# The convolution's taps as ScalarE products and VectorE sums, dealt by projection ticks

**Profile.** How to read it: one execution, slowest core, us unless ns; L and a number is a source line. 1 busy time by engine, 2 the same in 40 slices (tenths; PEclk the granted TensorE clock), 3 DMA queues, 4 the chain that set the end, 5 groups by cost and what they waited for, 6 DMA issues and landing times. The chain is left out here.

```text
span 1090.9 us, 17671 instructions; the slowest of 8 cores (1061.9 to 1090.9 us)
## 1 busy us (share of the span) xinstructions
PE 887.7 (81%) x6084; PEld 757.9 (69%) x6084; DVE 684.3 (63%) x2258; ACT 300.0 (27%) x807; POOL 545.7 (50%) x932
## 2 busy tenths in 40 slices
PE   4873588877898899779789997599998997478897
PEld 4762587776788788578678885388677886256683
DVE  1760867867586787768788988636635568314221
ACT  2341223323142333224233422113232232012210
POOL 3340866757465566757576757607626557000000
PEclk9996678985797898679889885568899898589899
DMA  6853465573557676374956631741242123239000
GB/s 180 243 164 86 145 119 75 158 149 64 137 119 193 99 216 147 97 162 125 180 135 164 172 75 38 198 129 32 72 105 54 44 50 105 93 116 331 9 1 19
DMA packets 48616, 130.89 MB, mean 120 GB/s; under 512 B 13648, under 2 KB 15888, under 8 KB 46864
## 3 DMA queue, kind: packets, MB, share of 16 engines
q1 hardware_dynamic: 45552, 126.61, 46.9%
q10 hardware_dynamic: 2976, 3.16, 0.9%
HBM read 127.60 MB, written 2.36 MB: 119 GB/s over the span
## 5 line engine op out<-in xcount | busy, mean ns | idle before, releaser
L1292 POOL TENSOR_TENSOR gs<-gs,D 128x336 f32<-128x336 f32 (+3 forms) x128 | 129.8, 1035 | 86.1 <-DMA gs<-packed_rows 86.1
L1535 DVE TENSOR_TENSOR tmp<-gs,ec 128x240 f32<-128x240 f32 (+7 forms) x480 | 121.7, 253 | 59.4 <-POOL gs L1292 44.6
L1538 DVE TENSOR_TENSOR ec<-ec,tmp 128x240 f32<-128x240 f32 (+7 forms) x480 | 128.6, 268 | 16.5
L1216 POOL TENSOR_TENSOR D<-D,A 128x32 f32<-128x32 f32 (+6 forms) x224 | 100.3, 448 | 16.1 <-POOL gs L1292 0.4
L752 PE MATMUL qkvb<-xnT,wt 128*128 128x131 f32 x576 | 92.5, 320 | 11.2 <-DVE z L1416 8.6
L752 PEld LDWEIGHTS qkvb<-xnT,wt 128*128 128x128 f32 x576 | 86.5, 230 | 15.0 <-issue 11.7
L752 PE MATMUL ag<-xnT,wt 128*128 128x128 f32 x672 | 96.6, 296 | 0.0
L752 PE MATMUL yacc<-xnT,wt 128*128 128x131 f32 x576 | 85.4, 304 | 8.6 <-DVE z L1416 8.2
L1335 POOL TENSOR_TENSOR mL<-mL,mask 128x256 f32<-128x256 f32 (+2 forms) x48 | 30.6, 641 | 123.1 <-ACT mL L1152 123.1
L752 PEld LDWEIGHTS ag<-xnT,wt 128*128 128x128 f32 x672 | 89.9, 209 | 3.2 <-issue 0.7
L752 PEld LDWEIGHTS yacc<-xnT,wt 128*128 128x128 f32 x576 | 80.2, 216 | 12.1 <-issue 10.3
(11 more groups left out here) (224 smaller groups left out, 1701.0 us busy)
## 6 DMA issues: line engine op xcount, KB each, us to landing
wt<-in_wall SPq DMA_DIRECT2D x56, 512.0 KB, 5.8
wt<-in_wall SPq DMA_DIRECT2D x32, 768.0 KB, 6.0
gs<-packed_rows SPq DMA_DIRECT2D x32, 576.0 KB, 6.3
gs<-packed_rows SPq DMA_DIRECT2D x32, 280.0 KB, 6.2
wt<-in_wall SPq DMA_DIRECT2D x24, 256.0 KB, 5.1
Wgu<-in_wgu SPq DMA_DIRECT2D x2, 2816.0 KB, 25.1
bbc<-beta_rows SPq DMA_DIRECT2D x4, 1024.0 KB, 5.0
W<-in_w SPq DMA_DIRECT2D x3, 1024.0 KB, 11.2
```

The source lines that it names most:

```text
L1216: mul = lambda out, x0, x1: chain.link(nc.gpsimd.tensor_tensor(out, x0, x1, ALU.mult))
L1292: nc.gpsimd.tensor_tensor(g, g, view(D, N % 2 * ROWS + ROW_AT[t0], [1, n], [0, qw]), ALU.mult).then_inc(dg_ready, 1)
L1535: chain.link(tt(tm, view(gs, N % NSLOT * 2 * ROWS + QW * ROW_AT[t], [QW * ROW(t), NH], [1, wd]), view(ec, e0, [QW * CH, NH], [0, wd]), ALU ...
L1538: ins = tt(rest, rest, tm, ALU.subtract)
```

**Starting point.**

| | us |
|---|---|
| time, median of 2 runs | 1135.15 (1112.93 and 1157.36) |
| profiled execution: its own time | 1092.63 |
| its span on the slowest core | 1090.9 |
| busy in the span: TensorE matmul | 887.7 (81%) |
| TensorE weight load | 757.9 (69%) |
| VectorE | 684.3 (63%) |
| GpSimd | 545.7 (50%) |
| ScalarE | 300.0 (27%) |

**Task.**

```python
B, S, HID = (4, 512, 512)
NH, DK, DV, KW = (16, 128, 128, 4)
q = silu(_dconv_causal(x @ Wq, cqw, cqb))     # depthwise: out[t] = sum_i w[c, i] * y[t - 3 + i] + b[c]
k = silu(_dconv_causal(x @ Wk, ckw, ckb))
v = silu(_dconv_causal(x @ Wv, cvw, cvb))
k = k.reshape(b, s, NH, DK) * DK ** (-0.5)
a = jax.nn.sigmoid(x @ Wa + ba).reshape(b, s, NH, DV)
beta = jax.nn.sigmoid(x @ Wb + bb)
# the scan over tokens, for every head
err = jnp.einsum('bhvk,bhk->bhv', St, k_t) - v_t
St = a_t[..., None] * St - (b_t[..., None] * err)[..., None] * k_t[:, :, None, :]
o_t = jnp.einsum('bhvk,bhk->bhv', St, q_t)
```

**Change tried.** In the scan, ScalarE makes all four products of a head's convolution from PSUM into four tiles of SBUF, one tap in each of the ticks 6h+4 to 6h+7, the bias with the last. VectorE adds them in two operations at ticks 6h+8 and 6h+9: both pairs at once over all projections of the head, then the two sums. ScalarE's sigmoid, VectorE's keys and GpSimd's queries and values follow at ticks 6h+10, 6h+12 and 6h+13; before, all of these hung on the chunk after the convolution. TensorE may write the bank again when ScalarE has read it (`z_set`), where it waited for VectorE (`z_ready`). The first tap of a head waits until the sums of the head before are done, as the tap tiles are shared. The first slab is left as it was. The hunks left out rename the slot index and a wait in the same manner.

```diff
--- before.py
+++ after.py
@@ -89,10 +89,11 @@
 
 PIECES = 6
 CONV_AT, GATE_AT, COMBINE_AT = 6, 9, 11
+TAPS_AT, DECAY_AT, SUMS_AT, SILU_AT, KEYS_AT_TICK = 4, 6, 8, 10, 12
 MOMENTS_AT, ROOT_AT, NORMED_AT = 20, 21, 22
 TURN_AT = NH * PIECES + 5
 BETA_AT = TURN_AT + 2
-LAST_TICK = (NH - 1) * PIECES + COMBINE_AT + 3
+LAST_TICK = (NH - 1) * PIECES + KEYS_AT_TICK + 2
 
 
 TICKS_PER_CHUNK = 7
@@ -119,17 +120,6 @@
             _at = TICKS[_more, _g, _s].stop
 
 assert TICKS[True, NG - 1, ("step", 1, TICKS_PER_CHUNK - 1)].stop >= LAST_TICK
-
-
-def conv_chunk(h):
-
-    ends = [TICKS[True, n // NCK, ("step", n % NCK, CH - 1)].stop for n in range(NG * NCK)]
-    return next(n for n in range(NG * NCK) if ends[n] > h * PIECES + CONV_AT)
-
-
-HEADS_AT = {n: [h for h in range(NH) if conv_chunk(h) == n] for n in range(-1, NG * NCK)}
-GATE_STEP, KEYS_STEP, VALUES_STEP = 0, 1, 2
-assert conv_chunk(NH - 1) + 1 < 2 + (NG - 1) * NCK
 
 
 def ticks_of(g, slot, more=True):
@@ -370,7 +360,7 @@
         betaT = sb("betaT", [NH, P])
         bbc = sb("bbc", [P, NH, P])
         beta_rows = nc.dram_tensor("beta_rows", (NWIN, NH, P), F32, kind="Internal").ap()
-        z = sb("z", [P, NZ, 3, P])
+        z = sb("z", [P, 2 + TAPS, 3, P])
         Sk = sb("Sk", [P, 4, 4, DK])
         mL8 = sb("mL8", [P, 256])
         mL16 = sb("mL16", [P, 2, 256])
@@ -534,6 +524,7 @@
             last_piece = PIECES - 1 if full(w + 1) else PIECES - 2
 
             wbufs = wt if scan else wt + [view(t, 0, [KT * P, 4], [P, KT], [1, P]) for t in (EO, OG)]
+            slot_of = lambda h: (H0 + h) % (2 if scan else NZ)
             qkvbs = [qkvb[:], yacc[:]]
             ags = [ag[:]] if scan else [ag[:], work[:, 0, :]]
             NBUF, NA = len(wbufs), len(ags)
@@ -714,11 +705,18 @@
                     who, count = ring.emptied(ring.at[name])
                     pe.wait_ge(work_by[who], count)
 
+                def projected_rows_read(heads):
+
+                    if heads > NH:
+                        pe.wait_ge(z_set, heads)
+                    else:
+                        pe.wait_ge(z_ready, heads)
+
                 def normed_transposed(count, before):
 
                     pe.wait_ge(xn_ready, count)
                     if before:
-                        pe.wait_ge(z_ready, before - 1)
+                        projected_rows_read(before - 1)
                     for k in range(KT):
                         last = nc.tensor.transpose(qkvb[:, k * P:(k + 1) * P], xt[:, k * P:(k + 1) * P], ident[:])
                     last.then_inc(xT_full, 1)
@@ -738,7 +736,7 @@
                         if h == 0:
                             pe.wait_ge(betaT_ready, w + 2)
                         if H0 + h >= 2:
-                            pe.wait_ge(z_ready, H0 + h - 1)
+                            projected_rows_read(H0 + h - 1)
                     if j == 3:
                         pe.wait_ge(w_gate[h % NBUF], weights_in(h))
                         if h >= NA:
...
@@ -1021,6 +1019,27 @@
                         last = nc.scalar.activation(z[:, s, j], bank[:, j * HP + HALO:(j + 1) * HP], ACT.Identity, bias=chan_s[:, h, 12 + j:13 + j],
                                                     scale=chan_s[:, h, j * TAPS + TAPS - 1:j * TAPS + TAPS])
                     last.then_inc(z_set, 1)
+
+                def tap_products(h, tap):
+
+                    n = H0 + h
+                    bank = qkvbs[h % 2]
+                    if tap == 0:
+                        act.wait_ge(qkvb_full, n + 1)
+
+                        act.wait_ge(z_ready, n)
+                        if n == NH:
+                            act.wait_ge(heads_ready, NH)
+                            act.wait_ge(values_ready, NH)
+                    for j in convs:
+                        out, src = z[:, 2 + tap, j], bank[:, j * HP + tap:j * HP + tap + P]
+                        scale = chan_s[:, h, j * TAPS + tap:j * TAPS + tap + 1]
+                        if tap == TAPS - 1:
+                            last = nc.scalar.activation(out, src, ACT.Identity, bias=chan_s[:, h, 12 + j:13 + j], scale=scale)
+                        else:
+                            last = nc.scalar.activation(out, src, ACT.Copy, scale=scale)
+                    if tap == TAPS - 1:
+                        last.then_inc(z_set, 1)
 
                 def decay_and_gate(h):
                     act.wait_ge(ag_full, H0 + h + 1)
@@ -1093,12 +1112,21 @@
                         keep_sums()
                     if more:
                         for h in range(NH):
-                            if t == PIECES * h + 3:
-                                head(h)
-                            if t == PIECES * h + 5:
+                            if not scan:
+                                if t == PIECES * h + 3:
+                                    head(h)
+                                if t == PIECES * h + 5:
+                                    decay_and_gate(h)
+                                if t == PIECES * h + GATE_AT + 1:
+                                    gate(h)
+                                continue
+                            if t == PIECES * h + SILU_AT:
+                                gate(h)
+                        for h in range(NH if scan else 0):
+                            if 0 <= t - PIECES * h - TAPS_AT < TAPS:
+                                tap_products(h, t - PIECES * h - TAPS_AT)
+                            if t == PIECES * h + DECAY_AT:
                                 decay_and_gate(h)
-                            if not scan and t == PIECES * h + GATE_AT + 1:
-                                gate(h)
                     if renorm and t == TURN_AT:
                         normed_transposed(w + 3)
                     if renorm and t == BETA_AT:
@@ -1195,9 +1223,6 @@
                             rows_to_memory(name[1])
                     if slot[0] == "node" and QW == 2:
                         keep_outputs(G * NCK + slot[1])
-                    if more and slot[0] == "step" and slot[2] == GATE_STEP:
-                        for h in HEADS_AT[G % NG * NCK + slot[1] - 1]:
-                            gate(h)
 
                 if scan:
                     in_slots(scan_slot, output, lambda i, h: None, lambda i: None, project,
@@ -1308,6 +1333,8 @@
                         context(CONTEXT[t - 1][1])
                     if not scan and (t - COMBINE_AT) % PIECES == 0 and 0 <= t - COMBINE_AT < NH * PIECES:
                         query_and_value((t - COMBINE_AT) // PIECES)
+                    if scan and more and (t - KEYS_AT_TICK - 1) % PIECES == 0 and 0 <= t - KEYS_AT_TICK - 1 < NH * PIECES:
+                        query_and_value((t - KEYS_AT_TICK - 1) // PIECES)
                     if more and t == NH * PIECES:
                         first_decays()
                     if renorm and t == ROOT_AT:
@@ -1352,9 +1379,6 @@
                     for name, _ in scan_tiles(G, slot):
                         if name in ring.grams:
                             mask(name)
-                    if more and slot[0] == "step" and slot[2] == VALUES_STEP:
-                        for h in HEADS_AT[G % NG * NCK + slot[1] - 1]:
-                            query_and_value(h)
                     if slot[0] == "step" and G * NCK + slot[1] + 1 < NGT * NCK:
                         N = G * NCK + slot[1] + 1
                         if slot[2] == DECAYS_AT and N % 2 == 0:
@@ -1420,9 +1444,25 @@
                         else:
                             marks["tap", s] = chain.mark(ins)
 
+                def sum_of_taps(h, part):
+
+                    n = H0 + h
+                    width = [1, nj * P]
+                    if part == 0:
+                        dve.wait_ge(z_set, n + 1)
+                        first = view(z, (2 * 3 + j0) * P, [3 * P, 2], width)
+                        marks["taps"] = chain.mark(tt(first, first, view(z, (4 * 3 + j0) * P, [3 * P, 2], width), ALU.add))
+                    else:
+                        dve.wait_ge(dve_chain, marks["taps"])
+
+                        dve.wait_ge(heads_ready, max(n - 1, NH))
+                        dve.wait_ge(values_ready, max(n - 1, NH))
+                        tt(view(z, (slot_of(h) * 3 + j0) * P, width), view(z, (2 * 3 + j0) * P, width), view(z, (3 * 3 + j0) * P, width),
+                           ALU.add).then_inc(z_ready, 1)
+
                 def combine(h, part):
 
-                    s = (H0 + h) % NZ
+                    s = slot_of(h)
                     by_group = lambda t: t.rearrange("p (b t) -> p b t", t=TS)
                     keys = view(kT, at_group(cn, 0) + h * TS, [GROUP, NG], [1, TS])
                     if part == 0:
@@ -1444,18 +1484,18 @@
                                 convolve(h, at - CONV_AT)
                             elif at in (COMBINE_AT, COMBINE_AT + 1):
                                 combine(h, at - COMBINE_AT)
+                    elif more:
+                        for h in range(NH):
```

(18 more changed lines are left out.)

**Outcome.** The edit cost 4.1% of the run time.

| | before | after |
|---|---|---|
| time, median (10 and 11 runs) | 1103.09 us | 1157.15 us |
| ratio, comparable executions alone | 1 | 1.041 (95% interval 1.028 to 1.054) |
| span of the profiled execution | 1090.9 us | 1131.9 us |
| busy: TensorE matmul | 887.7 | 898.4 |
| VectorE | 684.3 | 639.2 |

The kernel became slower by 4.1%. The medians differ by more, since the ratio leaves out executions in which some cores ran at a lower clock than the others. The median given above for the kernel before, 1135.15 us, was of two runs; with eight more it is 1103.09.

The account below looks back on a forecast made before the run. VectorE and TensorE were taken as close to full, VectorE setting the third window's pace. Of VectorE's 49 us relief, 10 to 12, some 5 and about 3 us by window summed to 19 us: 1116 us predicted, range 1078 to 1143.

Parts of the forecast that it names:

- VectorE and TensorE are both close to full there: In the three scanned windows that still project heads; at 550 to 600 us VectorE is busy 43.55, TensorE 43.84 of 50.
- VectorE gets 49 us back: 384 tap operations, about 114 us, leave VectorE; two additions per head, 65 us in all, come in.
- 19 of the 49 us reach the end: Gain expected by window: 10 to 12 us in the third, some 5 in the second, about 3 in the first.
- The nine taps behind the node are in the worst place: In the shown chunk TensorE's product was out at 599.9 us; VectorE used it only at 602.19, behind nine tap operations.
- ScalarE has 150 us more to do: Four operations per convolution instead of one: 3.5 us more per head of three, about 150 over the scan, under 70% busy.
- The way to the other side: ScalarE's in-order taps delay drains by 1 us in each of 48 chunks beyond the gain, ending near 1160 us; slower: 0.17.
- A head's first product waits for the sums of the head before: On ScalarE in the scan, each head's first tap waits until VectorE has added up the head before; no size given.

**Why the prediction was wrong.**

The prediction was 1116 us, 19 us faster than before, from VectorE's relief, with a range of 1078 to 1143. The kernel took 1157.15 us (median) against 1103.09 and was slower by 4.1%. The forecast started from 1135.15 us, the median of two executions of the kernel before; from the 1103.09 of ten, the same 19 us would have given 1084.

**The main cause.** VectorE's first addition of a head stands one tick behind the last product that it needs, and ScalarE makes that product too late for it. In a kernel with two sets of tap tiles, otherwise dealt as the change, the ratio to the kernel before was 1.046. With its sums, sigmoid, keys and values three ticks later and nothing else changed it was 1.002, and VectorE's wait in front of that addition fell from 49.9 to 0.2 us (44.3 us in the change itself). The timeline of the change shows why the product is late: VectorE and TensorE do not stand at the same tick in their programs, as VectorE is ahead in a chunk's serial steps while TensorE works off its pieces of projection, and ScalarE stands where TensorE does, because in its program the products lie between drains of TensorE's banks. So the addition makes VectorE wait for TensorE's place in mid-chunk, and the serial steps behind it are late: one that could start at 598.2 us started at 602.7. The chunk's updates are late with them, and then TensorE, which turns them. On two cores with the same granted clock (0.80), the three slabs with projections took 617.0 us with the addition one tick behind and 588.1 with it three ticks later, and TensorE's waits for the updates were 81.2 and 63.7 us, which is 17.5 of the 28.9 us.

Not all of the loss is there at an equal clock. In the comparable executions, the cores with a mean granted clock from 0.835 to 0.845 took 1107.1 us at the median with the addition one tick behind (5 cores), 1077.2 three ticks later (3 cores), and 1078.1 in the kernel before on that chip (8 cores): 29 to 30 us. Over all cores of these executions the medians are 1118.4, 1074.9 and 1071.4 us, at granted clocks of 0.828, 0.847 and 0.850. So some 14 to 18 us go with a lower granted clock in the slower kernel. It goes with the place of the additions, as the chip was the same; how the one brings the other no run shows.

Point by point:

- *VectorE and TensorE are both close to full there.* Right: 43.6 and 43.8 us of 50. But this was taken to mean that VectorE's busy time was what the time hung on.
- *VectorE gets 49 us back.* Right, 45.1 us (684.3 to 639.2).
- *19 of the 49 us reach the end.* This step failed. The sum priced VectorE's work and not its new place: it had no term for waits that the new order makes, and it put ScalarE's extra products at nothing. The new place costs the 4.1%: with the products and sums but the order of before, the kernel took 0.999 of the time before. That it was not faster either is the second term: the relief was worth about 18 us (1105.5 with ScalarE's extra products alone, 1087.1 with the taps taken off VectorE too), close to the 19 forecast, and the extra products cost about as much (1105.5 against 1088.0 for the kernel before on that chip). The split is rough, as VectorE also waited 12.7 us for ScalarE's own, later product in the first of these kernels and 7.3 us for products in the second.
- *The nine taps behind the node are in the worst place.* Wrong in the main. In the chunk that the prediction read, the product had been ready for 2.3 us when VectorE took it. Over the scan those taps mostly stood where VectorE would have waited: with the dealing by ticks alone, VectorE's own taps kept, its wait for the node's product grew from 16.7 us in 12 waits to 43.3 us in 34 (between 100 and 780 us), and the kernel took 1.7 to 2.5% longer. One chunk stood for forty-eight.
- *ScalarE has 150 us more to do.* Mis-sized: 93.9 us (300.0 to 393.9). The price was taken from three operations with a bias, 1.16 us; three products without one took 0.88 us, and nine in a row 2.42, so that each began about 0.12 us before the one ahead of it had ended. The Trainium skill, "ScalarE: Activation LUTs", What ACT_TABLE_LOAD costs, gives about 93 ns to each per-partition pointer operand and as much overlap to operations back to back; the trace roughly agrees, with 378 ns without and 476 to 512 ns with the bias for a single one, and with that overlap of 0.12 us.
- *The way to the other side: ScalarE's taps delay its drains by 1 us in each chunk, 1160 us.* The time was near by luck, as it was counted from a base 32 us too high, and the mechanism was another: ScalarE's load without the dealing cost 1.5 to 1.6% (16 to 18 us, not 48), and TensorE's wait for ScalarE's drain of the node's turned updates (UTs) was 8.3 us after and 7.7 before.
- *A head's first product waits for the sums of the head before.* No effect on the time was seen: with two sets of tiles, where it waits for the head before that one, the ratio was 1.046, against 1.041 in the change.

What stays open: the cost of the dealing by ticks alone (1.7 to 2.5%) does not show in the kernel with the sums three ticks later (1.002, up to 1.015 by its interval). There VectorE waits as long for the node's product (41.5 us in 35 waits, against 43.3 in 34), so this wait is not a loss by itself; but VectorE is busy 36 us less. That the relief pays for the dealing there is likely, and was not tested by itself. The sigmoid and the keys need the sums and moved along with them; ScalarE's wait for the sums, at its sigmoid, fell from 100.6 to 42.7 us (100 to 780 us), and no run tells what that adds beside the additions' own wait.

**What to carry to other kernels.**

When engines walk through one list of slots, an operation may be cheap and still cost its wait: count, for each new dependency, how many slots lie between maker and user, and which engine the maker really keeps pace with. Give several slots of slack (three were enough here, one was not), or put the work where its engine waits anyway; see in the waits of the whole stage whether a block of work delays what is behind it or fills a gap, not in one chunk. Busy time that moves off a nearly full engine is a gain only if no new wait takes its place and the engine that gets it has none to share.

**What the runs showed of the hardware.**

VectorE's additions with both inputs in SBUF varied in duration, and the taps from PSUM did not. Before the change the taps took 334 to 353 ns in all 480 cases; the first addition of each head after it:

```profile
L1454 DVE TENSOR_TENSOR z<-z x48: 679/948/1921, 112.8 to 707.7; 128x768 f32<-128x768 f32 x32, 128x512 f32<-128x512 f32 x16
```

The one of 1921 ns, at 600.89 us, ran while GpSimd was in its two products over `gs` (600.53 to 603.77 us). GpSimd's busy time, for the same 932 operations, was 573.8 us in the change and 574.1 with the products and sums in the order of before, against 545.7 before and 546.2 with ScalarE's extra products and VectorE's own taps: it goes with VectorE's additions and not with ScalarE's work. The Trainium skill, "SBUF — State Buffer", Who interferes with whom, says that a VectorE instruction with two SBUF inputs contends with a GpSimd one that reads SBUF; the trace agrees, by about 28 us on GpSimd's side. Taps from PSUM have only one input in SBUF besides the scale, and their durations show nothing of it. It is not the cause of the loss, since the kernel with the order of before had it too and took 0.999 of the time before. No run made the sums from PSUM.
